# The low part of a transposed activation computed on VectorE instead of TensorE and ScalarE

**Profile.** How to read it: one execution, slowest core, us unless ns; L and a number is a source line. 1 busy time by engine, 2 the same in 40 slices (tenths; PEclk the granted TensorE clock), 3 DMA queues, 4 the chain that set the end, 5 groups by cost and what they waited for, 6 DMA issues and landing times.

```text
span 98.5 us, 2300 instructions
## 1 busy us (share of the span) xinstructions
PE 87.0 (88%) x641; PEld 76.7 (78%) x641; DVE 77.2 (78%) x269; ACT 60.1 (61%) x152; POOL 66.6 (68%) x62
## 2 busy tenths in 40 slices
PE   5765999789968999999999999999999999979730
PEld 1132986366747979999999999999999999969520
DVE  1569525979978699988999898899989889659430
ACT  1419607016498857886797778679777867552200
POOL 6400000070899999999998998999899899595000
PEclk9999955799999999999999999999999999999997
DMA  2999800006350355476727837662972220202351
GB/s 44 381 368 418 349 3 0 0 7 212 111 211 2 113 210 151 175 256 239 250 106 208 275 156 256 257 232 108 316 206 115 106 106 1 106 32 78 110 187 40
DMA packets 6552, 16.01 MB, mean 163 GB/s; under 512 B 744, under 2 KB 1256, under 8 KB 6544
## 3 DMA queue, kind: packets, MB, share of 16 engines
q1 hardware_dynamic: 6112, 15.44, 44.6%
q10 hardware_dynamic: 432, 0.47, 1.5%
HBM read 11.71 MB, written 4.19 MB: 161 GB/s over the span
## 4 chain that ended last, share of the span: by engine, by line
PE 70%; DVE 13%; POOL 5%; ACT 3%; DMA 3%; issue 2%; DVEq 0%; POOLq 0%
PE b_ps L796 21%; PE a_ps L796 19%; PE g_ps L826 7%; PE t_ps L783 6%; PE t_ps L880 4%; PE t_ps L789 4%; PE dp_ps L848 3%; DMA lens<-in_mask 3%; DVE plug_x L559 2%; DVE ends L509 2%; PE b_ps L860 2%; POOL t_sb L732 2%; PE plug_ps L855 1%; POOL w_lo L750 1%; POOL xt_lo L727 1%
## 5 line engine op out<-in xcount | busy, mean ns | idle before, releaser
L732 POOL TENSOR_TENSOR t_sb<-t_sb,in_sb 128x512 f32<-128x512 f32 x15 | 19.7, 1312 | 5.8 <-ACT t_sb L311 5.8
L721 POOL TENSOR_TENSOR out_sb<-x_sb,second_sb 128x512 f32<-128x512 f32 x16 | 20.7, 1295 | 0.8 <-DVE x_sb L456 0.8
L796 PE MATMUL b_ps<-w_hi,x1t_hi 128*128 128x256 f32 x62 | 17.6, 284 | 0.7 <-ACT x1t_lo L332 0.7
L796 PE MATMUL b_ps<-w_hi,x1t_lo 128*128 128x256 f32 x62 | 17.5, 282 | 0.0
L796 PE MATMUL b_ps<-w_lo,x1t_hi 128*128 128x256 f32 x62 | 17.4, 281 | 0.0
L736 POOL TENSOR_TENSOR dp_lo<-dp_f,dp_hi 128x256 fp32r<-128x256 f32 x8 | 5.9, 737 | 16.6 <-ACT dp_hi L336 16.6
L727 POOL TENSOR_TENSOR xt_lo<-in_sb,xt_hi 128x512 fp32r<-128x512 f32 x13 | 16.9, 1298 | 0.0
L796 PE MATMUL a_ps<-w_hi,xt_hi 128*128 128x256 f32 x52 | 16.3, 314 | 0.3 <-POOL xt_lo L727 0.3
L456 DVE TENSOR_TENSOR x_sb<-g_ps,t_sb 128x512 f32<-128x512 f32 x16 | 11.0, 690 | 6.3 <-PE g_ps L826 6.1
L796 PE MATMUL a_ps<-w_hi,xt_lo 128*128 128x256 f32 x52 | 14.7, 282 | 0.0
L796 PE MATMUL a_ps<-w_lo,xt_hi 128*128 128x256 f32 x52 | 14.6, 281 | 0.0
(11 more groups left out here) (107 smaller groups left out, 208.9 us busy)
## 6 DMA issues: line engine op xcount, KB each, us to landing
in_sb<-in_x SPq DMA_DIRECT2D x16, 512.0 KB, 3.8
out_x<-out_sb SPq DMA_DIRECT2D x15, 256.0 KB, 2.0
ctx_sb<-in_ctx SPq DMA_DIRECT2D x8, 256.0 KB, 3.9
second_sb<-in_second SPq DMA_DIRECT2D x1, 640.0 KB, 6.2
first_sb<-in_first ACTq DMA_DIRECT2D x1, 258.0 KB, 3.0
out_x<-out_sb SPq DMA_DIRECT2D x2, 128.0 KB, 1.9
con<-in_consts ACTq DMA_DIRECT2D x1, 138.0 KB, 4.3
msk<-in_masks ACTq DMA_DIRECT2D x1, 66.0 KB, 5.8
```

The source lines that it names most:

```text
L721: G.tensor_tensor(out_sb[:, q, h], x1_sb[:, q, h], b2_b.unsqueeze(1).to_broadcast([P, 2, D]), ALU.add).then_inc(s["x1b_done"], 1)
L732: G.tensor_tensor(t_sb[:, h], t_sb[:, h], x_sb[:, q, h], ALU.add).then_inc(s["tx_done"], 1)
L796: last = T.matmul(bank, xs[:, k, :], ws[:, k, :], start=k == 0 and ws is wh and xs is xh, stop=k == KB - 1 and xs is xl)
```

**Old kernel.**

| what | value |
|---|---|
| time, median of 3 runs (lowest to highest) | 100.92 us (100.29 to 103.63) |
| profiled execution, its own time | 100.29 us |
| its span in the profile | 98.5 us |
| mean granted TensorE clock | 0.959 |
| TensorE matmul busy | 87.0 us (88%) |
| VectorE busy | 77.2 us (78%) |
| ScalarE busy | 60.1 us (61%) |
| GpSimd busy | 66.6 us (68%) |

**Task.**

```python
# x: (8, 512, 256) f32, ctx: (8, 1024, 512) f32
x  = x + tanh(g_xattn) * depool_block(layernorm(x), ctx, mask)
#        rmsnorm(.) * g_res @ W_in.T + b_in, plus the gathered rows of a decaying scan over ctx
x1 = x
x  = x1 + tanh(g_ffn) * (layernorm(x1) @ W.T + b + (layernorm(x1) @ V_r) @ C.T)
```

**Patch.** The minus-identity matmul and ScalarE's second copy go, with the tile `neg_ident` and the semaphore `lo2_mm`. VectorE computes `x1t_lo` as `t2_ps` minus `x1t_hi`, as the first operation of its half-step, once ScalarE has written `x1t_hi`.

```diff
 # ScalarE
-            def low2(i, h):
-                wait(act, "lo2_mm", i + 1)
-                nc.scalar.copy(x1t_lo[:, h], t2_ps[:]).then_inc(s["lo2"], 1)
...
-            act.wait_ge(s["ident_made"], 1)
-            nc.scalar.mul(neg_ident[:], ident[:], -1.0)
...
-                    if has_prev:
-                        low2(i + h - 1, ph)
-                    if h == 0 and ahead:
-                        pass
 # VectorE
+            def low2(i, h):
+                wait(dve, "hi2", i + 1)
+                V.tensor_tensor(x1t_lo[:, h], t2_ps[:], x1t_hi[:, h].bitcast(F32), ALU.subtract).then_inc(s["lo2"], 1)
...
                     ahead = not over and not last
+                    if has_prev:
+                        low2(i + h - 1, ph)
                     if first and h == 0:
 # TensorE
-            def low2(i, h):
-                wait(pe, "hi2", i + 1)
-                T.matmul(t2_ps[:].rearrange("p a b -> p (a b)"), neg_ident[:], x1t_hi[:, h].rearrange("p a b -> p (a b)"),
-                         start=False, stop=True, skip_group_check=True).then_inc(s["lo2_mm"], 1)
...
-                    if has_prev:
-                        low2(i + h - 1, ph)
```

More of the change, by code:

```diff
@@ L55, in build_gated_depool_ffn @@
         ident = sb("ident", [P, P])
-        neg_ident = sb("neg_ident", [P, P], F32R)
         first_sb = sb("first_sb", [P, F_END])
@@ L175, in build_gated_depool_ffn @@
                  "w2_hi_ready", "w2_split", "b_scaled", "w1_hi_ready", "w1_split", "xt_hi_done", "xt_lo_done",
-                 "a_done", "t_done", "tx_done", "g_done", "x1_done", "t2_done", "hi2", "lo2_mm", "lo2",
+                 "a_done", "t_done", "tx_done", "g_done", "x1_done", "t2_done", "hi2", "lo2",
                  "b_done", "sums1", "stats1", "std1_s", "s1_done", "sums2", "stats2", "std2_s", "s2_done",
```

**Estimate beforehand.** The prediction took VectorE to become the bound of the repeated pairs, at about 9.4 us each. It summed 100.9 + 3.3 (five pairs) - 1.4 (outside them) = 102.8 us, range 100.7 to 104.9.

**Effect.** New time over old: 1.069, so slower.

The changed kernel takes 107.85 us (median of 12 runs, 106.81 to 109.38), against 101.51 us before (12 runs, 99.75 to 103.63): 1.069 of before, 95% interval 1.062 to 1.076. The profiled execution took 106.81 us, with a span of 105.0 us against 98.5 us.

A forecast was written before the change was run, and what follows sets the result against it.

The forecast's parts named there:

- VectorE becomes the bound of the repeated part: Repeated pairs, about 40 to 83 us: VectorE, 92% busy before, replaces full TensorE as the bound, at about 9.4 us a pair.
- The new operation lasts 0.69 us and holds the queue for 0.61 us: VectorE's new subtraction, once per half-step: like the residual operation (PSUM and SBUF, 128x512), 0.69 us long, queue held 0.61 us.
- it would not wait for the high part: New subtraction in each half-step: the high part's conversion ends 2.2 us before the residual, so it should not wait.
- 1.22 us more per pair, 0.55 us of it filled into idle time, leaves 0.67 us, a pair of about 9.4 us: VectorE in the repeated pairs: 1.22 us added, 0.55 us of waiting for TensorE filled, 0.67 us more a pair.
- What ScalarE is relieved of, a copy of 0.59 us per half-step, is put at nothing: ScalarE in each half-step: a 0.59 us copy goes from an engine not full; no term in the sum.
- 0.23 us of TensorE per half-step and the waits in lead-in and tail bring 1.4 us outside the five pairs: Outside the five pairs: removed matmuls about 0.5 us first, 0.5 last, low-part wait about 0.4 us shorter; together 1.4 us.
- 3.3 us forecast for the five pairs: Five repeated pairs: 0.67 us more each on VectorE, 3.3 us more in all.
- The sign: Whole kernel: slower, 102.8 us from 100.9; chances faster 0.06, within 2% 0.43, slower 0.51.

**Why the prediction was wrong.**

The kernel after took 107.85 us where 102.8 had been forecast. The main cause of the measured outcome, 1.069 of before (1.062 to 1.076), is a collision that the change sets up between two operations that it does not touch. Once in each pair of half-steps VectorE scales the context rows (`u_sb`, 128x256, both tensor inputs in SBUF, as all tiles are but those that TensorE writes, which lie in PSUM). In the kernel after this operation starts 0.08 us after a GpSimd operation that reads SBUF, ends only 0.28 us after that one has ended, and lasts 1.46 us in place of 0.48. With one of its inputs read from PSUM instead and the repeated part otherwise as in the kernel after, it lasts 0.46 us, and the kernel takes 1.008 of before (1.001 to 1.016). So about 6 of the 6.9% are the collision. The Trainium skill states the rule, in "SBUF — State Buffer", section "Who interferes with whom": a VectorE instruction with two SBUF inputs contends with a GpSimd instruction that reads SBUF, one with at most one SBUF input (outside the two-port modes) does not, and the one that issues first goes first. The traces agree with it, with 1.46 us for the first form and 0.46 us for the second, each starting about 0.1 us behind a GpSimd operation. They agree on the order too: with `u_sb`'s operation 0.23 us ahead it lasts 0.47 us, and the GpSimd operation behind it 1.37 us in place of 1.28.

Point by point:

- *VectorE becomes the bound of the repeated part.* Right. VectorE is busy 9.84 us of 10, TensorE 8.87, though about 1 us of each pair's busy time is the collision.
- *The new operation lasts 0.69 us and holds the queue for 0.61 us.* Right: 0.68 us, with 0.59 us to the next start. That it would not wait for the high part is right as well: it waited once, for 0.4 us.
- *1.22 us more per pair, 0.55 us of it filled into idle time, leaves 0.67 us, a pair of about 9.4 us.* This is the step that failed. It is wrong twice, and the larger error is that it had no term for the other VectorE operations, which it took at their old durations: the pair takes 10.03 us, since `u_sb`'s operation grew by 0.98 us. The smaller error goes the other way. More time could be filled than was read off: the two residual additions now start 0.32 us after the start of the operation ahead of them, where it had been 0.83 and 0.58 us, which gives 0.77 us (the idle time in the rows was 0.42 and 0.15 us; the rest is that records of successive operations overlap by about 0.1 us where nothing is waited for), and the new operations take 1.18 us a pair, not 1.22; without the collision the pair is 9.05 us, 0.41 more than the 8.64 of before.
- *What ScalarE is relieved of, a copy of 0.59 us per half-step, is put at nothing, as it is not full.* This was the hidden half of the failed step. The copy that went had stood ahead of the scaling that makes `t_sb` (the first product times its row factor), and `t_sb` releases a GpSimd addition. Without the copy that addition starts a third of a microsecond earlier (61.24 against 61.58 us in two kernels whose pairs start together), just ahead of `u_sb`'s operation. With the kernel before and VectorE's extra load alone, ScalarE's copy in place, the collision does not occur in the settled pairs (9.05 us each) and the kernel takes 1.015 of before (1.006 to 1.024). With a useless ScalarE copy put back into the kernel after, the pair falls from 10.03 to 9.06 us and the time to 1.025 of before (1.005 to 1.045).
- *0.23 us of TensorE per half-step and the waits in lead-in and tail bring 1.4 us outside the five pairs.* Too large. A product's one wait for the low part did fall, from 1.0 to 0.5 us, and with the low part left out altogether the kernel takes 0.963 of before (0.954 to 0.972), so relief there is. But in the kernel after with the collision taken away the five pairs take 1.7 us more than before (45.26 against 43.53) and the span is 1.4 us longer (99.9 against 98.5), so that all the rest gives back only 0.3 us: what lies behind the last `u_sb` operation is 0.7 us shorter (20.45 against 21.15), and what lies ahead of the first of the five pairs is 0.4 us longer (34.19 against 33.82). Why the lead-in gains nothing was not tried.

The sum, over the five whole pairs between the six `u_sb` operations of the repeated part: 43.53 us before, 45.26 us after without the collision, 50.16 us after. VectorE's load costs 1.7 us and the collision 4.9 us, and a sixth meeting, 1 us, falls behind the last of these starts. The 1.7 us are net of a meeting that the kernel before has in its first pair (9.04 us, against 8.62 for the others): with the same operand moved to PSUM in the kernel before the five pairs take 43.11 us, so that the load by itself is nearer to 2.1 us. The spans differ by less than the six meetings, 105.0 against 99.9 us, in good part since the profiled execution of the kernel after was 0.58 us ahead of the other at its very first `u_sb` operation (13.39 against 13.97), before any meeting.

The forecast of 102.8 us was close to a kernel without the collision (102.48 us measured), and that in part by luck: 3.3 us forecast for the five pairs where 1.7 came, less 1.4 us outside them where 0.3 came. The sign was right and the size was not.

A warning stood in the trace of before: of these six repeats of `u_sb`'s operation four took 0.47 to 0.48 us, one 0.60, and one 1.25 us, and the last two both ended 0.28 us behind a GpSimd operation, the longest having begun 0.32 us into one.

**What to carry to other kernels.**

An operation whose duration varies between repeats of one form, as `u_sb`'s did from 0.47 to 1.25 us, may have a partner that it collides with; before loading its engine or relieving another, look for the partner and ask whether the change keeps them apart. Relief of an engine off the critical path moves what it releases: here taking 0.6 us off ScalarE per half-step let GpSimd start earlier and cost 1 us per pair on VectorE. Where a VectorE operation with two SBUF inputs meets a busy GpSimd and a PSUM tile has room, try one input in PSUM: here that took the operation from 1.46 to 0.46 us and the kernel from 1.069 to 1.008 of before.

**What the runs showed of the hardware.**

The time that VectorE waits for GpSimd is in no wait or idle row: it is inside the operation's own duration, so that VectorE shows as busy. Whether it started 0.08, 0.32 or 0.56 us into GpSimd's operation, `u_sb`'s ended 0.28 us after that (at 65.18, 35.07 and 53.00 us in three kernels); undisturbed it lasts 0.45 to 0.48 us in all, also when it starts in the last 0.2 us of GpSimd's. GpSimd pays less in return: its next operation, of 1.29 to 1.30 us, lasts 1.45 us. With the gain in PSUM neither pays, 0.46 us and 1.27 us for two that start 0.11 us apart. And the collision repeats in the same phase: in the kernel after all six take 1.44 to 1.49 us, while with the ScalarE copy put back the first takes 1.49 us and the other five 0.46 to 0.48. What fixes the phase beyond the release of GpSimd's addition was not tried.
